# The scan's input in PSUM, and B and C repeated over the partitions by DMA, in a state-space stage

**Trace summary.** The page is one execution under the profiler, slowest core; times in us unless marked ns, Lnnn a source line. Parts: engine busy times, 40 slices in busy tenths (PEclk is TensorE's granted clock), DMA queues, the critical chain, the costliest instruction groups (busy, mean ns, idle before and its releaser), DMA issues. The chain is left out here.

```text
span 2585.3 us, 23963 instructions
## 1 busy us (share of the span) xinstructions
PE 1810.3 (70%) x7388; PEld 1141.5 (44%) x7388; DVE 1852.2 (72%) x1740; ACT 983.6 (38%) x1985; POOL 1018.9 (39%) x463
## 2 busy tenths in 40 slices
PE   7988991886566766766765765766766766673993
PEld 3566771554333333433433432433333333343993
DVE  3165531111599999999999999999999999932343
ACT  0122331111354544544544544544544545321331
POOL 3122203001234554554554553554554554813003
PEclk9898965998577887887887888888888888875897
DMA  9100002231100000000000000000000000033112
GB/s 213 56 1 0 0 0 83 59 88 50 43 1 0 0 0 11 1 0 6 0 0 11 1 0 6 0 0 11 1 0 5 1 0 0 0 73 122 37 40 68
DMA packets 34635, 64.08 MB, mean 25 GB/s; under 512 B 6988, under 2 KB 28512, under 8 KB 33304
## 3 DMA queue, kind: packets, MB, share of 16 engines
q1 hardware_dynamic: 27875, 50.93, 7.4%
q0 software_dynamic: 6656, 11.91, 1.5%
HBM read 45.59 MB, written 17.20 MB: 24 GB/s over the span
## 5 line engine op out<-in xcount | busy, mean ns | idle before, releaser
L1797 POOL TENSOR_TENSOR c_states<-states,c_repeated 128x1104 f32<-128x1104 f32 x256 | 753.0, 2947 | 770.8 <-DVE states L1760 744.8
L1760 DVE TENSOR_TENSOR_SCAN states<-decay,state_in 128x1104 f32<-128x1104 f32 x256 | 790.6, 3089 | 1.3 <-DVE state_in L1746 1.3
L1506 PE MATMUL banks<-c_states,const_ident 128*128 128x368 f32 x1536 | 641.7, 563 | 141.2 <-DVE y L1729 83.4
L1506 PEld LDWEIGHTS banks<-c_states,const_ident 128*128 128x128 f32 x1536 | 339.6, 229 | 339.9 <-DVE y L1729 89.0
L1642 ACT ACTIVATE decay<-dt,a_neg 128x352 f32<-128x352 f32 x768 | 393.2, 576 | 85.1 <-DVE dt L1700 84.4
L1746 DVE TENSOR_TENSOR state_in<-dt_x,banks 128x1104 f32<-128x1104 f32 x256 | 329.3, 1287 | 14.6 <-PE banks L1494 11.5
L1648 ACT ACTIVATE c_repeated<-banks 128x368 f32<-128x368 f32 x256 | 119.1, 465 | 227.4 <-PE banks L1499 227.0
L1670 DVE SCALAR_TENSOR_TENSOR conv_sum<-conv_in,layer_conv,conv_sum 128x368 f32<-128x368 f32 x144 | 179.4, 1256 | 11.0 <-ACT conv_sum L1569 7.6
L1433 PE MATMUL banks<-ss_un,layer_in 96*128 96x368 f32 x384 | 141.1, 508 | 30.3 <-ACT ss_un L1550 30.3
L967 DVE TENSOR_TENSOR moe_expert_hidden<-moe_gate_silu,banks 128x460 f32<-128x460 f32 x32 | 20.3, 633 | 195.3 <-ACT moe_gate_silu L949 195.3
L1499 PE MATMUL banks<-bc_parts,const_spread 96*128 96x368 bf16 x256 | 91.3, 356 | 61.7 <-ACT c_repeated L1648 61.7
(11 more groups left out here) (251 smaller groups left out, 2558.5 us busy)
## 6 DMA issues: line engine op xcount, KB each, us to landing
signal<-in_x SPq DMA_DIRECT2D x4, 2109.4 KB, 16.9
moe_expert_in<-in_moe_in SPq DMA_DIRECT2D x8, 768.0 KB, 7.8
moe_all_in<-in_moe_in SPq DMA_DIRECT2D x1, 4608.0 KB, 24.1
moe_all_out<-in_moe_out SPq DMA_DIRECT2D x1, 4608.0 KB, 35.5
moe_expert_out<-in_moe_out SPq DMA_DIRECT2D x8, 384.0 KB, 8.9
slots<-zeros SPq DMA_DIRECT2D x1, 2880.0 KB
moe_slot_rows<-slots SPq DMA_DIRECT2D x30, 96.0 KB, 1.9
results<-moe_tile_results SPq DMA_DIRECT2D x30, 96.0 KB, 1.6
```

Of the source, the lines that this page charges most:

```text
L1506: mm = pe.matmul(banks[d][:, 0:CT], consts["ident"][:], prod[:, s % DEEP, d * CT:(d + 1) * CT], start=(s == 0), stop=(s == DS - 1))
L1760: dve.tensor_tensor_scan(hs[:, s % DEEP], da[:, s % DEEP].rearrange("p d b t -> p (d b t)"), dbx[:, s % DEEP], 0.0, ALU.mult, ALU.add).the ...
L1797: pool.tensor_tensor(prod[:, s % DEEP].rearrange("p (d t) -> p d t", d=DT3), hs[:, s % DEEP].rearrange("p (d t) -> p d t", d=DT3), cs[:, s ...
```

**Old kernel.**

| what | us |
|---|---|
| runs, median (lowest, highest) | 2587.27 (2585.74, 2589.32) |
| span of the profiled execution | 2585.3 |
| one chunk: start of L1698 on VectorE at 1100.86 and again at 1198.65 | 97.8 |
| VectorE, GpSimd, ScalarE, TensorE busy in 1000 to 1400 us | 387.6, 208.0, 193.5, 270.1 |
| convolution steps, L1670, in 700 to 2100 us (x128) | 163.6 |
| four split steps, L1680 to L1686, in 700 to 2100 us (x15 each) | 29.1 |
| VectorE idle ahead of L1691 for ScalarE's dt_exp, in 700 to 2100 us | 5.5 |

**Reference program.**

```python
def _mixer(u, p):
    xz = jnp.einsum('bld,ed->ble', u, p['in_proj_w'])
    x, z = jnp.split(xz, 2, axis=-1)
    ...
    x_dbl = jnp.einsum('bld,ed->ble', x, p['x_proj_w'])
    dt, Bm, Cm = jnp.split(x_dbl, [DT_RANK, DT_RANK + D_STATE], axis=-1)
    dt = jax.nn.softplus(jnp.einsum('blr,dr->bld', dt, p['dt_proj_w']) + p['dt_proj_b'])
    A = -jnp.exp(p['A_log'])
    def step(h, xs):
        dt_t, B_t, C_t, x_t = xs
        dA = jnp.exp(dt_t[:, :, None] * A)
        h = dA * h + (dt_t * x_t)[:, :, None] * B_t[:, None, :]
        y = jnp.einsum('bds,bs->bd', h, C_t)
        return (h, y)
    ...
```

**Change tried.**

`feed` writes its result to three PSUM banks, single-buffered, directly ahead of the scan that reads it. The x projection is stored once in SBUF by ScalarE, written to a small DRAM buffer, and from there repeated over the partitions by DMA into b_repeated and c_repeated, four states at a time. The split, the spreading matmuls and ScalarE's copy of C are gone.

```diff
-        bc = sb("bc_parts", [3 * 2 * DS, 2, CT], BF16)
+        xd = sb("x_projected", [XD, CT])
+        QS = 4
+        NQ = DS // QS
+        bt = sb("b_repeated", [128, DS, CT])
+        ct = sb("c_repeated", [128, DS, CT])
...
-        dbx = sb("state_in", [128, DEEP, DT3 * CT])
+        fed_in = psum[:, 3:6].rearrange("p b c -> p (b c)")[:, 0:DT3 * CT]
         hs = sb("states", [128, DEEP, DT3 * CT])
-        cs = sb("c_repeated", [128, DEEP, CT])
...
+            def repeat_states(n, c, q):
+                if not is_first(n):
+                    sp.wait_ge(fed, DS * (n - 1) + QS * (q + 1))
+                    sp.wait_ge(produced, DS * (n - 1) + QS * (q + 1))
+                states = slice(QS * q, QS * (q + 1))
+                for tile, first, landed in ((bt, 0, b_landed[q]), (ct, DS, c_landed[q])):
+                    rows = bc_rows[c % 2, first + QS * q:first + QS * (q + 1)]
+                    sp.dma_start(tile[:, states], rows.unsqueeze(0).broadcast_to([128, QS, CT])).then_inc(landed, 16)
+
+            def chunk_loads(n, l, c):
+                sp.wait_ge(xd_stored, n + 1)
+                sp.dma_start(bc_rows[c % 2], xd[0:2 * DS]).then_inc(bc_written, 16)
+                sp.wait_ge(bc_written, 16 * n + 16)
+                for q in range(NQ):
...
+                    repeat_states(n, c, q)
...
-            def spread_b(n, c, s):
...
-            def spread_c(n, c, s):
...
+            def store_x(n):
                 act.wait_ge(x_summed, n + 1)
                 act.wait_ge(dt_summed, DT3 * n + 1)
-                act.activation(dtr[low, :], banks[6][low, 0:CT], ACT.Copy).then_inc(dtr_stored, 1)
...
+                act.activation(xd[:], banks[6][0:XD, 0:CT], ACT.Copy).then_inc(xd_stored, 1)
...
-                    act.activation(cs[:, s % DEEP], banks[5][:, 0:CT], ACT.Copy).then_inc(c_stored, 1)
...
-            def split_bc(n, c):
...
             def feed(n, c, s):
                 i = DS * n + s
-                dve.wait_ge(b_spread, i + 1)
+                dve.wait_ge(b_landed[s // QS], 16 * n + 16)
                 if s == 0:
                     dve.wait_ge(dtx_ready, n + 1)
-                if not (is_first(n) and s < DEEP):
-                    dve.wait_ge(scanned, i - DEEP + 1)
-                dve.tensor_tensor(dbx[:, s % DEEP].rearrange("p (d t) -> p d t", d=DT3), dtx[:, c % 2],
-                                  banks[3 + s % 2][:, 0:CT].unsqueeze(1).broadcast_to([128, DT3, CT]), ALU.mult).then_inc(fed, 1)
+                if not (is_first(n) and s == 0):
+                    dve.wait_ge(scanned, i)
+                dve.tensor_tensor(fed_in.rearrange("p (d t) -> p d t", d=DT3), dtx[:, c % 2],
+                                  bt[:, s].unsqueeze(1).broadcast_to([128, DT3, CT]), ALU.mult).then_inc(fed, 1)
 
             def states(n, l, c):
                 for s in range(DS):
                     i = DS * n + s
-                    if s + 1 < DS:
-                        feed(n, c, s + 1)
-                    elif not is_last(n):
-                        feed(n + 1, c + 1, 0)
+                    feed(n, c, s)
                     dve.wait_ge(fed, i + 1)
                     dve.wait_ge(decayed, i + 1)
...
-                    dve.tensor_tensor_scan(hs[:, s % DEEP], da[:, s % DEEP].rearrange("p d b t -> p (d b t)"), dbx[:, s % DEEP], 0.0,
+                    dve.tensor_tensor_scan(hs[:, s % DEEP], da[:, s % DEEP].rearrange("p d b t -> p (d b t)"), fed_in, 0.0,
...
-                                       cs[:, s % DEEP].unsqueeze(1).broadcast_to([128, DT3, CT]), ALU.mult).then_inc(produced, 1)
+                                       ct[:, s].unsqueeze(1).broadcast_to([128, DT3, CT]), ALU.mult).then_inc(produced, 1)
```

More of the change, by code:

```diff
@@ L18 @@
 F32 = mybir.dt.float32
-BF16 = mybir.dt.bfloat16
 U32 = mybir.dt.uint32
@@ L216, in embed @@
         patches = [sb(f"patches{u}", [CHANNEL_ROWS, PATCH, CB, T]) for u in range(2)]
-        part_rows = sb("const_part_rows", [6 * DS, 2 * DS])
         w = sb("patch_w", [CHANNEL_ROWS, PATCH, D])
@@ L223, in embed @@
         const_landed = sem("constants_landed")
-        spread_made = sem("spread_made")
         x_landed = [sem(f"signal{u}_landed") for u in range(2)]
@@ L247, in _ @@
             for name, src in const_srcs.items():
-                sp.dma_start((part_rows if name == "part_rows" else consts[name])[:], src).then_inc(const_landed, 16)
+                sp.dma_start(consts[name][:], src).then_inc(const_landed, 16)
             for c in range(2, NC):
@@ L279, in _ @@
             pool.wait_ge(zeroed, 1)
-            pool.wait_ge(const_landed, 16 * len(const_srcs))
-            pool.tensor_copy(consts["spread"][:], part_rows[:].unsqueeze(2).broadcast_to([6 * DS, 2 * DS, 128])).then_inc(spread_made, 1)
         @block.tensor
@@ L1280 @@
     "square": 1, "root": 3, "affine": 6, "store": (7, 7, 8, 9, 9, 10), "first tap": (7, 8, 8), "silus": 10,
-    "low rank": 10, "store mid": 13, "soften": 12, "log": 14,
-    "centre": 0, "eps": 2, "scale": 5, "convolve": (8, 8, 9), "split": 10, "plus one": 13,
+    "store x": 10, "soften": 12, "log": 14,
+    "centre": 0, "eps": 2, "scale": 5, "convolve": (8, 8, 9), "plus one": 13,
     "finish": 14, "mixed": 15, "skip": 2,
@@ L1285, with state_space @@
 }
-def state_space(nc, banks, consts, resid, params_in, params_conv, dt_w, params_out, a_log):
+def state_space(nc, psum, banks, consts, resid, params_in, params_conv, dt_w, params_out, a_log, bc_rows):
     with ExitStack() as ctx:
@@ L1306, in state_space @@
         x_w = conv_p[:, o + 2 * DT3:].rearrange("p (d e) -> p d e", d=DT3)
-        dtw = sb("layer_dt_w", [DH, DI])
+        XD = 2 * DS + DTR
+        dtw = sb("layer_dt_w", [XD, DI])
         out_p = sb("layer_out", [128, DT3 * (1 + D)])
@@ L1313, in state_space @@
         xc = sb("ss_xc", [DH, 2, CT])
-        sq = sb("ss_sq", [DH, 2, CT])
         xn = sb("ss_xn", [DH, 2, CT])
         un = sb("ss_un", [DH, 2, CT])
+        sq = un
         padded = sb("conv_in", [128, DT3, CB, T + DCONV - 1])
@@ L1320, in state_space @@
         zs = sb("gate_silu_z", [128, 2, DT3, CT])
-        dtr = sb("dt_low_rank", [DH, CT])
-        rest = sb("bc_rest", [2 * DS, CT])
-        mid = sb("bc_mid", [2 * DS, CT], BF16)
-        bc = sb("bc_parts", [3 * 2 * DS, 2, CT], BF16)
+        xd = sb("x_projected", [XD, CT])
[3 more added lines that the diff above has]
+        ct = sb("c_repeated", [128, DS, CT])
         xb = sb("dt_in", [128, DT3, CT])
@@ L1352, in state_space @@
         x_summed = sem("x_proj_summed")
-        dtr_stored = sem("dt_low_rank_stored")
-        bc_step = sem("bc_step")
-        bc_mid_stored = sem("bc_mid_stored")
+        xd_stored = sem("x_projected_stored")
+        bc_written = sem("bc_rows_written")
+        b_landed = [sem(f"b_states{q}_landed") for q in range(NQ)]
+        c_landed = [sem(f"c_states{q}_landed") for q in range(NQ)]
         low_rank_zeroed = sem("low_rank_zeroed")
@@ L1366, in state_space @@
         dtx_ready = sem("dtx_ready")
-        b_spread = sem("b_spread")
-        c_spread = sem("c_spread")
-        c_stored = sem("c_stored")
         decayed = sem("decay_ready")
@@ L1380, in state_space @@
         LAG = 3
-        LEAD = 1
         Z = 2 * DT3
@@ L1406, in _ @@
             sp.dma_start(conv_p[:], params_conv[0]).then_inc(in_landed, 16)
-            sp.wait_ge(low_rank_zeroed, 2)
-            sp.dma_start(dtw[2 * DS:2 * DS + DTR, :], dt_w[0]).then_inc(in_landed, 16)
+            sp.wait_ge(low_rank_zeroed, 1)
+            sp.dma_start(dtw[2 * DS:XD, :], dt_w[0]).then_inc(in_landed, 16)
             sp.dma_start(a_exp[:], a_log).then_inc(a_landed, 16)
[L1410 to L1420, removed]
+            def repeat_states(n, c, q):
[6 more added lines that the diff above has]
+                    sp.dma_start(tile[:, states], rows.unsqueeze(0).broadcast_to([128, QS, CT])).then_inc(landed, 16)
@@ new lines, in chunk_loads @@
+            def chunk_loads(n, l, c):
[3 more added lines that the diff above has]
+                for q in range(NQ):
+                    if c == 1 and q == NQ - 1:
+                        sp.wait_ge(added, n)
+                        sp.dma_start(out_p[:], params_out[l]).then_inc(out_landed, 16)
+                    repeat_states(n, c, q)
+                if c == NC - 1 and not is_last(n):
+                    sp.wait_ge(dt_stored, DT3 * (n + 1) + 1)
+                    sp.dma_start(in_p[:], params_in[l + 1]).then_inc(in_landed, 16)
+                    sp.dma_start(conv_p[:], params_conv[l + 1]).then_inc(in_landed, 16)
+                    sp.dma_start(dtw[2 * DS:XD, :], dt_w[l + 1]).then_inc(in_landed, 16)
@@ L1422, in _ @@
+            for n in range(NC * LAYERS):
+                chunk_loads(n, n // NC, n % NC)
         @block.tensor
@@ L1439, in project_x @@
                 for d in range(DT3):
-                    mm = pe.matmul(banks[6][0:2 * DS + DTR, 0:CT], x_w[:, d], xa[:, c % 2, d], start=(d == 0), stop=(d == DT3 - 1))
```

(53 more changed lines are left out.)

**Predicted.** VectorE was taken to set the pace in the scan stage. Per chunk 97.8 - 9.8 - 3.7 + 5 + 6 - 3 + 2 = 94.3 us, times sixteen about 55 us less: 2535 us, range 2440 to 2650.

**Effect.** Slower: a run takes 6.2% more time than it did.

The changed kernel took 2746.99 us (median of 4 runs, 2743.82 to 2750.53) against 2588.3 us for the kernel before in the same comparison: a ratio of 1.0616, 95% interval 1.0598 to 1.0633. It is 6.2% slower.

What follows compares the result with a forecast made beforehand.

Steps and rivals of the forecast that it cites:

- The step that failed: After each scan, feed should start within 0.04 us, ahead of GpSimd's product at 0.08 us, hiding the product under the next scan.
- Feeds directly behind a scan: Feeds with no other VectorE step between them and the scan: expected to go before GpSimd's product, with no blocking counted.
- those behind another VectorE step: Feeds in the four states per chunk where another VectorE step follows the scan: blocked for an estimated 6 us in all.
- The slower case: GpSimd takes the path first after every scan; feeds wait 2.5 us in eight further states, 20 us per chunk; slower: 0.22.
- scan: 16 x (3.061 - 2.453): Scan reads its second operand from PSUM and stays at 2.45 us, giving back about 9.8 us per chunk.
- splitting B and C, now gone, and its wait: The removed splitting operations on VectorE with their wait: some 3.7 us given back per chunk.
- feed and scan waiting for each other: Feed and scan no longer run one state ahead: an estimated 0.3 us per state, 5 us per chunk added.
- feed held up: Feed, now reading two SBUF tiles, blocked by GpSimd's product only where another VectorE step lies between: 6 us per chunk.
- convolution: The convolution steps in the chunk get back some 3 us.
- softplus late: A shorter chunk leaves ScalarE's softplus late by perhaps 2 us.
- the two waits: Apparently two added terms per chunk: 5 us for feed and scan waiting for each other, 2 us for late softplus.
- The copies by DMA: Copies repeating B and C over the partitions: expected to have some 20 us of slack, with no term in the sum.

**Why the prediction was wrong.**

**The main cause.** Feed and GpSimd's product wait for the same scan. The product starts 0.08 us after its end, feed 0.11 us after it, so the product goes first, and feed, which now has two SBUF operands, stands still until it is over: 3.66 us instead of 1.3 us. So it was in 123 of the 135 states in which feed follows a scan directly; in the 12 in which the product started 0.16 us behind the scan, feed took 1.32 us. A state with nothing between scan and feed takes 6.25 us. Before the change most states of the last chunk, in which nothing stands between either, took some 4.62 us (timeline of the kernel before, from one scan to the next):

```profile
2223.06 3.50 DVE L1760 TENSOR_TENSOR_SCAN states<-decay,state_in 128x1104 f32<-128x1104 f32 x1
...
2227.68 3.51 DVE L1760 TENSOR_TENSOR_SCAN states<-decay,state_in 128x1104 f32<-128x1104 f32 x1
```

The order is the cause and not only goes with it. With one small GpSimd instruction put ahead of each product, so that feed mostly goes first, the kernel took 2499.1 us instead of 2747.0; with the product held back until the next feed is done, 2302.5 us. With the product cut to a third, feed directly behind a scan became shorter by the same 1.55 us as the product.

The Trainium skill, page "SBUF — State Buffer", section "Who interferes with whom", describes this as an exclusive lock on a port pair, held for a whole instruction by whoever issues first, and touched by VectorE instructions with two SBUF inputs. The traces agree where feed follows a scan directly: 3.66 us for feed when it comes second, 3.62 us for the product when it does, and an undisturbed 2.45 us for the scan, which has one SBUF input left.

**The step that failed.** The prediction said that feed "should start within 0.04 us" of the scan's end "and so go first". That is what the trace before shows for a VectorE step that waits for an elementwise step (dt ends at 1203.46 us, dt_x starts at 1203.49). Behind a scan it was 0.11 us, and GpSimd's 0.08 us, which was read rightly, lies below that. A margin of 0.04 us, read at another pair of instructions, carried the sign of the forecast. Feeds directly behind a scan, which the sum put at no wait at all, waited 2.36 us each in seven states of a chunk, 16.5 us together; those behind another VectorE step, put at 6 us, waited 4.4 us. The slower case that the prediction named, the product first after every scan, is close to what came, and the chance of 0.22 that it got was too low for what the rows could tell.

**The sizes of the rest.** Per chunk, from both traces:

| term, us per chunk | forecast | measured |
|---|---|---|
| scan: 16 x (3.061 - 2.453) | -9.8 | -9.7 |
| splitting B and C, now gone, and its wait: (29.1 + 26.9) / 15 | -3.7 | -3.7 |
| feed and scan waiting for each other | +5 | +2.3 |
| feed held up: 16 x (2.657 - 1.287) | +6 | +21.9 |
| convolution: 9 x (1.288 - 1.037) | -3 | -2.3 |
| softplus late | +2 | 0 |
| chunk | 94.3 | 106.2 |

The row on feed and scan waiting for each other is VectorE's idle time ahead of feeds and scans, less the time by which their records overlap the step before, in the mean of 15 chunks: -1.25 us per chunk before, +1.00 us after. The measured terms add up to 105.9 us from the 97.4 us before.

Only feed is far off: 15.9 us per chunk, 254 us in 16 chunks. Take it away and 2747 becomes some 2493 us, close to the 2499 us of the kernel in which feed mostly went first; the sum of 2535 us was about right for that order, with 5 us per chunk too much for the two waits. The slower case was put at 2830 us (its own terms, 94.3 + 20 us a chunk, give some 2850) because it charged eight full waits of 2.5 us per chunk and kept the partial ones; the trace shows seven of 2.36 us (3.66 - 1.30) and three partial ones (feeds of 2.98, 2.29 and 3.04 us). The 2 us allowed for a late softplus didn't come: VectorE waited for that step once, ahead of the first chunk, 11.8 us after and 5.5 us before. The last chunk, which has no next one threaded into it, is the worst: it and the stages behind it took 21 us longer than before (2742.1 - 2313.2 against 2585.3 - 2177.4), with 6.25 us for most of its states in place of some 4.62.

**What was right.** The scan runs undisturbed once its input lies in PSUM, 2.45 us in all 256 cases (2.453 to 2.455). The copies by DMA cost little: with them left out from the second chunk on the kernel took 2731.0 us, 16 us less, and those sit in which of the two went first behind another VectorE step. The same page of the Trainium skill says that DMA doesn't contend with the engines for SBUF; feed's unchanged 3.66 us in that run agrees.

**What to carry to other kernels.**

When two engines share a path, moving an operand off it for one instruction and onto it for another is worth what the order of the two makes of it; look which of them is released first by the same event, to the hundredth of a microsecond. Don't leave that order to chance: a wait that holds the longer instruction back until the short one on the critical engine is through turned 2747 us into 2302 us. Whether the same wait would have helped the kernel before, whose scan took 3.88 us beside a product, wasn't tried. A start time is carried over only from the same pair of instructions, and where the margin is as small as the readings' own spread, both outcomes deserve a like chance.

**What was not expected of the hardware.**

- With a difference of 0.03 us between two starts went an order that cost 248 us; adding an instruction ahead of each product, of 0.19 us where nothing held it up, gave it back.
- A VectorE step that waits for a scan starts 0.11 us after its end (once, with the copies left out, 0.03 us); one that waits for feed starts 0.03 us after it (feed ends at 1117.41, the scan starts at 1117.44).
- The recorded start alone doesn't always tell who goes first when another VectorE step stands between scan and feed. This product of the changed kernel starts half a microsecond ahead of feed, and yet it is held up while feed isn't (timeline, 1156 to 1178 us):

```profile
1156.65 4.17 POOL L1749 TENSOR_TENSOR c_states<-states,c_repeated 128x1104 f32<-128x1104 f32 x1 [3.98 <-DVE states L1716]
1157.15 1.30 DVE L1705 TENSOR_TENSOR banks<-dt_x,b_repeated 128x1104 f32<-128x1104 f32 x1
```

  It starts 0.24 us behind the end of its scan. The same state of a later chunk, with the product 0.08 us behind its scan and feed just where it was, came out the other way (2105 to 2115 us):

```profile
2107.29 2.45 DVE L1716 TENSOR_TENSOR_SCAN states<-decay,banks 128x1104 f32<-128x1104 f32 x1
2109.66 0.89 DVE L126 TENSOR_TENSOR ss_xc<-resid,banks 96x736 f32<-96x736 f32 x1
2109.83 2.52 POOL L1749 TENSOR_TENSOR c_states<-states,c_repeated 128x1104 f32<-128x1104 f32 x1 [3.74 <-DVE states L1716]
...
2110.48 3.04 DVE L1705 TENSOR_TENSOR banks<-dt_x,b_repeated 128x1104 f32<-128x1104 f32 x1
```

  All 15 chunks with this step follow suit: feed took 1.30 us in the 12 where the product came 0.23 us behind the scan, 3.04 us in the 3 where it came 0.08 us behind it. There the outcome went with what the product did within 0.24 us of the scan's end, half a microsecond ahead of feed's start. What kept the later product from the path until feed was done stays open. Behind the residual addition not even that tells them apart: with the copies left out, a product 0.08 us behind its scan lost in nine chunks and won in five, with the starts of product and feed alike to 0.02 us.
